# First instance of a fused two-network kernel: other places for two groups of high-and-low splits on ScalarE and VectorE

### What is the reference?

```python
def _L0_gnn_ref(h, adj, W_left, W_right, W_lin, b_lin, ln_a, ln_b):
    for l in range(2):
        m_left = jnp.einsum('bsh,oh->bso', h, W_left[l])
        m_right = jnp.einsum('bsh,oh->bso', h, W_right[l])
        u_left = jnp.einsum('bih,bjh->bij', h, m_left) / temper
        u_right = jnp.einsum('bih,bjh->bij', h, m_right) / temper
        u = u_left * adj_tri + u_left * diag_mask + u_right * jnp.swapaxes(adj_tri, 1, 2)
        delta_exp_u = jnp.exp(u) * adj
        attention = delta_exp_u / (jnp.sum(delta_exp_u, axis=2, keepdims=True) + 1e-10)
        h_lin = jnp.einsum('bsh,oh->bso', h, W_lin[l]) + b_lin[l]
        ctx = jnp.matmul(attention, h_lin)
        h = jax.nn.relu(_layer_norm(ctx, ln_a[l], ln_b[l]))
    return h

x = _layernorm(x + _L0_gnn_ref(x, adj, ...))
x = _layernorm(x + _L1_gnn_ref(x, adj, ...))
```

### Which lines change?

All of it is in the first instance of the first step (`k == 0 and first`, on VectorE `none_before`). On ScalarE the copies of the second group's x come behind those of N0, N1 and N2, where they stood ahead of N0. Layer 1's weights (`HEAD_MATS` is 3, `KC` is 3) are split one matrix at a time: left, on ScalarE behind the copy of H1 and on VectorE ahead of the first masking of scores; right, behind the second exponential and behind the second masking; linear, at the end of the instance, where all three stood.

```diff
@@ ScalarE, body
-                    if k == 0:
+                    if k == 0 and not first:
                         for c in range(KC):
                             split_x(it, ng, c)
                     split_n(it, l, g, range(0, LEAD))
+                    if k == 0 and first:
+                        split_n(it, l, g, range(LEAD, LEAD + 1))
+                        for c in range(KC):
+                            split_x(it, ng, c)
...
-                    split_n(it, l, g, range(LEAD, 2 * KC))
+                    split_n(it, l, g, range(LEAD + (k == 0 and first), 2 * KC))
...
                     split_h(it, l, g, 0)
                     split_h(it, l, g, 1)
+                    if k == 0 and first:
+                        for c in range(KC):
+                            split_weight(HEAD_MATS, c)
...
                     exps(it, l, g, range(1, 2))
+                    if k == 0 and first:
+                        for c in range(KC):
+                            split_weight(HEAD_MATS + 1, c)
                     split_p(it, l, g)
                     split_h(it, l, g, 2)
                     split_h(it, l, g, 3)
                     if k == 0 and first:
-                        for m in range(HEAD_MATS, len(mats)):
-                            for c in range(KC):
-                                split_weight(m, c)
+                        for c in range(KC):
+                            split_weight(HEAD_MATS + 2, c)
@@ VectorE, body
+                    if none_before:
+                        for c in range(KC):
+                            split_weight(HEAD_MATS, c)
                     mask_scores(it, l, g, range(0, 1))
                     if nl:
                         turn(it, nl, ng)
                     mask_scores(it, l, g, range(1, 2))
+                    if none_before:
+                        for c in range(KC):
+                            split_weight(HEAD_MATS + 1, c)
...
                     if none_before:
-                        for m in range(HEAD_MATS, len(mats)):
-                            for c in range(KC):
-                                split_weight(m, c)
+                        for c in range(KC):
+                            split_weight(HEAD_MATS + 2, c)
```

### What did one profiled run look like?

How to read it: one execution, slowest core, us unless ns; L and a number is a source line. 1 busy time by engine, 2 the same in 40 slices (tenths; PEclk the granted TensorE clock), 3 DMA queues, 4 the chain that set the end, 5 groups by cost and what they waited for, 6 DMA issues and landing times.

```text
span 1715.3 us, 31072 instructions
## 1 busy us (share of the span) xinstructions
PE 1665.4 (97%) x9566; PEld 1576.8 (92%) x9566; DVE 1355.3 (79%) x3110; ACT 730.2 (43%) x1654; POOL 952.5 (56%) x965
## 2 busy tenths in 40 slices
PE   8999999999999999999699999999999999999994
PEld 7888989989989898998699999999999999999994
DVE  4877777777877787787678888988888888888877
ACT  4343343334334343443344454444444454454442
POOL 4364454546446454545465756657566665666743
PEclk8999999999999999999899999999999999999997
DMA  7322223222322322333421130301313012130201
GB/s 210 89 80 87 82 81 84 84 79 79 98 76 73 83 80 79 98 96 93 100 66 20 56 63 19 84 13 55 61 36 79 1 62 54 37 79 5 69 1 37
DMA packets 210295, 117.11 MB, mean 68 GB/s; under 512 B 156480, under 2 KB 204096, under 8 KB 210240
## 3 DMA queue, kind: packets, MB, share of 16 engines
q1 hardware_dynamic: 193344, 110.13, 23.3%
q10 hardware_dynamic: 16896, 6.29, 1.7%
HBM read 78.64 MB, written 37.75 MB: 68 GB/s over the span
## 4 chain that ended last, share of the span: by engine, by line
PE 34%; DVE 6%; issue 5%; POOL 3%; ACT 1%; SPq 1%; DMA 0%; DVEq 0%; POOLq 0%; ACTq 0%
PE core_bank L1037 23%; PE core_bank L1049 6%; PE core_u L1009 2%; POOL n_hl L1222 1%; DVE core_o L1387 1%; PE core_bank L995 1%; DVE n_hb L1343 1%; DVE core_o L1369 1%; ACT n_hs L1133 1%; POOL n_ht L1216 1%; DVE core_o L1399 1%; PE core_u L1029 1%; PE core_u L1018 1%; DVE n_hs L1343 1%; PE core_u L1021 0%
## 5 line engine op out<-in xcount | busy, mean ns | idle before, releaser
L1037 PE MATMUL core_bank<-core_w,n_ht 128*128 128x384 f32 x3456 | 619.6, 336 | 2.5 <-DVE n_hb L1343 2.5
L1037 PEld LDWEIGHTS core_bank<-core_w,n_ht 128*128 128x128 f32 x3456 | 600.3, 188 | 2.8 <-DVE n_hb L1343 2.8
L350 PE MATMUL core_bank<-n_ht,core_w 128*128 128x512 f32 x1728 | 414.5, 395 | 9.1 <-DVE n_n L684 4.1
L350 PEld LDWEIGHTS core_bank<-n_ht,core_w 128*128 128x128 f32 x1728 | 323.7, 189 | 84.7 <-DVE n_ht L679 10.0
L1222 POOL TENSOR_TENSOR n_hl<-n_hb,n_hl 128x384 fp32r<-128x384 f32 x256 | 271.9, 1083 | 74.6 <-ACT n_hl L1140 74.6
L578 POOL TENSOR_TENSOR n_hl<-n_hb,n_hl 128x384 fp32r<-128x384 f32 x128 | 119.2, 942 | 263.6 <-ACT n_hl L457 263.3
L1140 ACT ACTIVATE n_hl<-n_hb 128x384 fp32r<-128x384 f32 x256 | 128.3, 521 | 202.8 <-DVE n_hb L1343 201.0
L373 PE MATMUL core_bank<-core_w,n_ht 128*128 128x384 f32 x1152 | 211.0, 335 | 0.0
L373 PEld LDWEIGHTS core_bank<-core_w,n_ht 128*128 128x128 f32 x1152 | 200.4, 188 | 2.5
L441 ACT ACTIVATE n_n<-core_bank 128x512 fp32r<-128x512 f32 x192 | 112.8, 593 | 192.2 <-PE core_bank L350 192.2
L684 DVE TENSOR_TENSOR n_n<-core_bank,n_n 128x512 fp32r<-128x512 f32 x192 | 124.1, 684 | 75.3 <-ACT n_n L441 75.2
(11 more groups left out here) (123 smaller groups left out, 2282.1 us busy)
## 6 DMA issues: line engine op xcount, KB each, us to landing
n_f<-in_x_t SPq DMA_DIRECT2D x48, 256.0 KB, 2.9
core_x<-in_x SPq DMA_DIRECT2D x16, 768.0 KB, 4.5
mid<-core_o SPq DMA_DIRECT2D x64, 192.0 KB, 1.9
x<-core_o SPq DMA_DIRECT2D x16, 768.0 KB, 3.7
core_x<-x SPq DMA_DIRECT2D x16, 768.0 KB, 4.5
out<-core_o SPq DMA_DIRECT2D x16, 768.0 KB, 3.6
n_xb<-x SPq DMA_DIRECT2D x60, 192.0 KB, 4.0
n_staging<-mid SPq DMA_DIRECT2D x32, 192.0 KB, 3.9
```

What stands on the lines that cost most here:

```text
L350: last = pe.matmul(ps[:, :], lhsT=W[l][side][a][:, k, c * P:(c + 1) * P], rhs=HT[g][b][:, k, :], start=(k == 0 and j == 0), stop=(k == KC ...
L1037: last = pe.matmul(ps[:, 0:D], lhsT=HT[g][:, a, c, t * P:(t + 1) * P], rhs=W[l][m][b][:, c, :], start=(c == 0 and j == 0), stop=(c == KC - ...
```

### How fast was the old version?

| what | us |
|---|---|
| median of 3 timed runs | 1716.48 (1714.43 to 1717.2) |
| the profiled execution's own time | 1717.15 |
| its span | 1715.3 |
| TensorE matmuls busy | 1665.4 (97%) |
| VectorE busy | 1355.3 (79%) |
| GpSimd busy | 952.5 (56%) |
| ScalarE busy | 730.2 (43%) |
| mean granted TensorE clock | 0.986 |
| TensorE busy in 0 to 20 us, clock there | 13.77, 0.79 |
| TensorE busy in 20 to 40 us, clock there | 20.00, 0.95 |
| TensorE busy in 40 to 60 us, clock there | 17.71, 1.00 |

### What happened to the run time?

The edit hardly moved the run time (-0.33%).

| | before | after |
|---|---|---|
| median, us | 1716.47 (1714.43 to 1718.82, 10 runs) | 1710.74 (1707.19 to 1714.46, 10 runs) |
| ratio after to before | | 0.9967, 95% interval 0.9959 to 0.9976 |
| profiled execution's own time, us | 1717.15 | 1713.4 |
| its span, us | 1715.3 | 1711.5 |

A forecast was written before the change was run, and what follows sets the result against it. The prediction took TensorE, 97% busy, to bound the kernel nearly everywhere. Its gains, 1.76 (first pause) + 1.7 (clock) + 2.1 (second pause) = 5.6 us, gave 1711.0 us, between 1708.5 and 1713.8 us.

The forecast's parts named there:

- The first pause: First instance, ahead of the third projection: TensorE's wait for the first projection to be drained goes, 1.76 us gained.
- The clock: Behind the first pause: half speed from about 18.5 to 21.9 us is expected not to occur, 1.7 us gained.
- The second pause: Second instance, ahead of its third projection: the 2.29 us wait behind VectorE's weight splits shrinks, some 2.1 us gained.
- The strongest way to be slower: Layer 1's weights land late, holding scores and combine 8 us or so: about 1719 us; slower by over 0.2%, chance 0.04.

### Why was the prediction right?

The forecast of 1711.0 us met a median of 1710.74 us, and its sum of 5.6 us a measured 5.7. The main cause of the gain is that two splits no longer stand, in the lists of ScalarE and VectorE, ahead of the drain that TensorE waits for; most of it comes from the x. With the x copies moved alone the kernel took 1713.27 us, 4.5 us less by the ratio (2.6 to 6.2); with the weights moved alone 1715.38 us, 2.2 us less (0.7 to 3.9); the kernel before took 1717.33 us in the runs beside them. That 5.6 met 5.7 so closely is in part luck: the measured gain is known only to lie between 4.1 and 7.0 us, and the sum left out one cost, told last in this list.

- *The first pause (1.76 us) goes altogether.* So it did: in the kernel after, ScalarE copies the first projection at 11.92 us instead of 16.07, and TensorE runs 51 matmuls from 8.53 us without a break. Before, ScalarE had stood idle for 1.26 us until the next x landed, with the finished projection behind it in its list; now the x comes behind the third projection.
- *The clock gives as much again (forecast 1.7 us).* So it did: from the start of the third projection to the start of the first linear tile TensorE took 9.92 us before (27.43 less 17.51), with the granted clock at 0.50, which is 1.2 GHz, from about 18.5 to 21.9 us, and 8.18 us in the kernel after (23.32 less 15.14, the start of that projection in its trace), at 1.00, which is 2.4 GHz. That is 1.7 us. With only the x moved the clock was 1.00 from 17.5 to 22 us too, and the interval of that gain, 2.6 to 6.2 us, lies above the 1.8 us that the pause alone would give. With 14 transposes that nothing uses put into the pause of the kernel before, and every split left where it was, these projections started at 17.55 us as ever, took 8.29 us by the same measure (25.84 less 17.55), and the kernel was 2.1 us faster by the ratio (0.5 to 3.6). Its profile alone would not settle it, as the clock had risen before the transposes began. The Trainium skill says in "TensorE: Matmul & The Clock Gate", Part 1, that "the default state is throttled, and activity releases the throttle"; the trace agrees: in the kernel after, TensorE worked without a break from 8.53 us, at 0.50 over 9 to 14 us and at 1.00 from 16 us.
- *The second pause shrinks by 2.1 us of its 2.29.* It shrank by 2.03, to 0.26 us. Layer 1's left weights fitted on ScalarE before its first exponential; TensorE was 4.11 us ahead of the kernel before by then, and against that lead the first masking of scores, at 30.00 us, was 1.1 us late (33.02 before) and the second, at 30.98 us, on time (35.08 before). The last linear tile was drained at 36.71 us, 2.1 us late (38.76 before), and the combine, from 38.02 us, still had no wait.
- *The strongest way to be slower, layer 1's weights landing late.* They had landed: ScalarE came to the left weights at 27.69 us directly behind its copy of the second linear tile and did all three in 1.34 us, although the DMA share was 1.08 over 26 to 28 us; the six slices behind them had no wait for a DMA either.
- *What the sum missed.* It priced the second pause, ahead of the second instance's third projection, at its own length and its clock at nothing; in the execution of the kernel before that was profiled the clock had stayed at 1.00 behind it. In both experiments that kept this pause, the one with the x moved alone and the one with the transposes, the clock did fall, and the 36 matmuls behind it took 10.06 and 10.08 us instead of 8.46. So by these rows removing it is worth 2.0 us in some executions and 3.6 in others. And 0.4 us of the lead in the profiled pair came from first matmuls that began earlier; the last of the first 18 ended between 14.3 and 15.9 us in the five profiles, so nothing shows it to be a gain of the change.

The two profiled executions alone would mislead: they differ by 3.8 us, because the one after paused longer early in the second network (3.58 against 2.50 us) and ran 54 matmuls there in 12.45 instead of 11.24 us. Until then it was 6.20 us ahead.

### What carries over to other kernels?

When TensorE waits for a bank to be drained, look at what the draining engine did in the meantime: an engine that works its list in order can hold back a finished result behind work that is not needed yet. Here ScalarE copied the next x at 14.24 us and TensorE first multiplied it at 38.01 us; moving such work to idle stretches cost TensorE nothing in this kernel, though VectorE drained one tile 2.1 us later. A pause of about 2 us at the start of a kernel can cost twice its length, as the clock may fall behind it, so price it by the matmuls that follow it, at both levels of the clock. With gains of 0.3%, compare leads at the same work in the traces, and the medians of many runs, and not the spans of one pair.

Larger losses remain in this kernel. TensorE waits 10.3 to 10.7 us between the two networks in the five profiles, and another 2.50 to 4.01 us early in the second. And in all five the clock was 0.50 over 11 to 12 us, among the first 18 matmuls and behind pauses for layer 0's weights (1.81 us in the kernel before).

### What did the runs show of the hardware that was not expected?

Equal pauses did not always bring the clock down. Behind the pause of 2.29 us in the second instance the clock stayed at 1.00 in the profile before (8.46 us for the 36 matmuls), but with the x alone moved, behind the same 2.29 us, it was 0.50 over 44 to 46 us (10.06 us). Behind idle stretches of 1.76 and 2.09 us in the first instance it fell to 0.50; behind one of 1.70 us that followed 1.69 us of transposes it did not. In that last execution the clock had also been up for longer (0.91 over 12 to 14 us, against 0.50 in the kernel before). What decides between them was not tried further. The Trainium skill, in "TensorE: Matmul & The Clock Gate", Part 1, calls the warm-up "run-variable", and the traces agree: over 12 to 14 us the mean granted clock was 0.50, 0.50, 0.50, 0.62 and 0.91 in the five profiles. How much of the spread of one kernel's times, from 1707.19 to 1714.46 us, is the clock, no run here shows.
